# A Mamba block with a quantised projection on one core: the first group's convolutions, half exponentials, dtx and tokens in another order

## The chip, the cores and the metric

The program runs on one core of a Trainium2 chip. The metric is the device time of one execution in microseconds (us), from start to end, lower is better. Engines are named as in the profile: PE multiplies matrices (PEld is its loading of weights), DVE works on vectors, ACT computes functions, POOL is the second, slower elementwise engine, SP issues transfers (DMA). Each engine runs its own instructions strictly in program order and waits at semaphores for the others.

## The reference

Four sequences of 1024 tokens with 128 features go through a Mamba layer in two directions, then a layer norm, a second norm with a ternary-weight projection, and a last norm. Cut to what matters here, one direction is:

```python
xz = h @ W_in.T                       # 128 -> 2 x 256
x, z = xz[..., :256], xz[..., 256:]
x = silu(causal_conv4(x) + conv_b)    # 4 taps, each channel by itself
x_dbl = x @ Wx.T                      # 64 for dt, 16 for B, 16 for C
dt = softplus(x_dbl[..., :64] @ Wdt.T + bdt)
dA  = exp(dt[..., None] * A)          # 256 channels x 16 states
dBx = (dt * x)[..., None] * Bm[:, :, None, :]
hc = dA_t * hc + dBx_t                # over the tokens t, one after the other
y_t = (hc * C_t).sum(states)
out = ((y + x * D) * silu(z)) @ W_out.T
```

All arithmetic is in 32-bit floating point.

## The kernel before

**Groups and units.** The work is cut into 16 groups (4 sequences, 2 directions, 2 chunks of 512 tokens), which follow each other in time. This text is about group 0, from its first scan at 24 us to the first scans of group 1 at 86 us. A group has 16 units, numbered n = 0 to 15, and each unit two halves of 128 rows (32 channels x 4 states) and 512 tokens. Half 2n + e is half e of unit n.

**One half.** ACT computes its factor dA with one exponential (a *half exponential*, line 905). DVE scans it along the 512 tokens (line 1232). The term dBx comes in one of two ways. For most units POOL multiplies the replicated product dtx = dt * x by B for both halves at once (`times_b`, line 620, "B of unit n"). For units 6, 7, 10 and 11 it comes by way of *tokens*: PE transposes dtx so that tokens lie on the partitions (`take_tokens`, line 1590, two calls for each group), ACT scales these transposes by columns of B (`scale_tokens`, line 822, eight instructions for each call, called "tokens" in this text), and PE turns the result back (`turn_tokens`, line 1602, "the turns"). In these units the factor lies in SBUF (`ring`) and the term in a PSUM bank; in the others the factor lies in PSUM.

**Banks.** Both uses share three PSUM banks `da_ps`, half h in bank h mod 3. So a half exponential or a turn for half h waits until half scan h - 3 has ended.

**After the scan.** The states are multiplied by C, for units 2, 3, 8 and 9 of group 0 on POOL (`times_c`, line 643, "C of unit n"), for the others on DVE, two units in one instruction (line 1148), against a bank that PE fills by a broadcast (line 1529). PE then adds the products of two units into `y_ps` (`add_units`, line 1538, "the additions").

**Preparing the next groups.** While group 0 is scanned, the same engines prepare group 1 and part of group 2: PE convolves (line 1458, eight matmuls for 128 channels, all into the bank `pre`), ACT takes the result (line 768) and applies Silu (lines 771 and 773; changing between Exp, Silu and Softplus costs a table load each way), PE makes x_dbl (line 1479), ACT copies it (line 781), PE makes u in two halves (line 1518), ACT takes them ("take u0", "take u1", line 788) and applies Softplus (line 798), POOL multiplies dtx (`times_step`, line 655), and SP's queue replicates dt and dtx over the partitions with 16 DMAs (line 414) for POOL's and ACT's next units.

**What sets the order.** Each engine has a loop over the 16 steps n of a group, written out by hand, in which tables say at which step an extra operation is issued. For group 0 they are these constants, and within one step the order is that of the code: on PE broadcast, turns for unit n + 1, second convolution, x_dbl, u, convolution for the group after next, additions, tokens' transposes; on ACT half exponentials up to the table's entry, second Silu, keeping of carried states, reading of the convolution, the stages of the next group, scaling of tokens; on POOL C of unit n - 1, B of unit n + 4, dtx.

- `FIRST_EXPS_AFTER[n]` (line 51): how many half exponentials ACT has issued when it comes to the rest of step n.
- `SECOND_CONVOLVE` (line 43): PE's step for the second half of group 1's convolution; `SECOND_SILU` and `SECOND_X_DBL`: steps of group 1's Silu (ACT) and x_dbl (PE).
- `FIRST_CONVOLVE`, `FIRST_CONVOLVE_READ` (line 44): PE's steps for the two halves of group 2's convolution, and ACT's step for reading the first of them.
- `FIRST_LATER_STAGES` (line 42): steps of group 1's stages, "dtx" among them, which is POOL's.
- `LATE` (line 45): how many steps later than elsewhere Silu, x_dbl and the first transposes of tokens come.
- `TOKENS_SCALED[0]`: ACT's steps for the first eight tokens of the next group, two each in steps 12 to 15.

The late transposes of group 0's own dtx are issued at PE's step 1, behind anything else of that step.

Of the kernel before, what the change touches and what calls it, by code (L numbers as in the profile page):

```python
# [17 lines left out]
NG = len(GROUPS)  # L18
# [20 lines left out]
CLOSING = {"save": 3, "start sum": 3, "gate": 2, "output": 4, "residual": 5, "mean": 6, "deviation": 6,  # L39
           "scale": 8, "keep": 9, "transpose": 10, "affine": 13, "largest": 15}  # L40

FIRST_LATER_STAGES = {"copy x_dbl": 6, "u0": 6, "take u0": 6, "u1": 7, "take u1": 7, "softplus": 8, "dtx": 9}
SECOND_CONVOLVE, SECOND_SILU, SECOND_X_DBL = 2, 5, 6
FIRST_CONVOLVE, FIRST_CONVOLVE_READ = (8, 8, 10, 10), 9
LATE = {"silu": 4, "x_dbl": 2, "tokens": 2}

EXPS_AFTER = ((2, 4, 6, 8, 10, 14, 14, 16, 18, 24, 24, 24, 26, 28, 30, 32),
              (2, 4, 6, 8, 10, 14, 14, 16, 18, 24, 24, 24, 26, 28, 30, 32),
              (2, 4, 6, 8, 10, 14, 15, 16, 18, 20, 22, 25, 26, 28, 30, 32),
              (2, 4, 6, 8, 10, 12, 14, 16, 18, 24, 24, 25, 26, 28, 30, 32))  # L50
FIRST_EXPS_AFTER = (2, 5, 6, 8, 10, 16, 18, 20, 24, 24, 24, 24, 26, 28, 32, 32)
B_AHEAD = 4
DA_BANKS = 3

# [6 lines left out]
TOKENS_SCALED = (((3, 2), (12, 13, 14, 15)), ((2, 3), (0, 1, 2, 3, 4)))  # L61
# [130 lines left out]
def build(nc, h, w_in, w_out, conv_w_f, conv_b_f, wx_f, wdt_f, bdt_f, alog_f, d_f,  # L192
# [10 lines left out]
    with ExitStack() as ctx:  # L203
        def sb(name, shape, dt=f32):
            return ctx.enter_context(nc.sbuf_tensor(name, shape, dt))
# [37 lines left out]
        dt, dtx = step[:, :, 0, :], step[:, :, 1, :]  # L243
        x_dbl = sb("x_dbl", [P, 2, CHUNK])
# [92 lines left out]
        def following(b, s):  # L337

            return (b, s + 1) if s + 1 < NG else (b + 1, 0)
# [5 lines left out]
        def prepares(prepare, b, s, n, last):  # L345

            nxt = following(b, s)
            if not (last and s == NG - 1):
                for stage, step in (LATER_STAGES if b or s else FIRST_LATER_STAGES).items():
                    if step == n:  # L350
# [6 lines left out]
        def late(b, s, stage):  # L357

            return 0 if b or s else LATE[stage]

# [239 lines left out]
        def _(pool):  # L600
# [73 lines left out]
            def batch(b, first, last):  # L674
                for s in range(NG):
                    group = NG * b + s
                    for n in range(UNITS):
# [5 lines left out]
                        elif not (last and s == NG - 1):  # L683
                            times_b(*following(b, s), n + B_AHEAD - UNITS)
                        if n == (LATER_STAGES if group else FIRST_LATER_STAGES)["dtx"] and not (last and s == NG - 1):
                            times_step(*following(b, s))
# [43 lines left out]
        def _(act):  # L730
# [76 lines left out]
            def scale_tokens(b, s, f, n, order):  # L807

                group = NG * b + s
                quads, slots = order  # L810
                work = [(k, t, i) for k in quads if k in TOKEN_QUADS[s] for t in range(2) for i in range(QUAD)]
                at = slots.index(n)
                for m in range(len(work) * at // len(slots), len(work) * (at + 1) // len(slots)):
                    k, t, i = work[m]
                    if m == 0:
                        act.wait_ge(dtx_t_ps, 2 * group + f + 1)
                        act.wait_ge(b_cols_in[s % 2], 16 * TT * (group // 2 + 1))
                    if f == 0 and t == 0 and i == 0:
                        before_it = last_with(*before(b, s), k)
                        if before_it[0] >= 0:  # L820
                            act.wait_ge(dbx_ps, turned(*before_it, k))
                    nc.scalar.activation(dbx_tok[k][:, 2 * f + t, :, i // NEAR, :, i % NEAR],  # L822
                                         c_ps[:, 1, t * INNER:(t + 1) * INNER].rearrange("p (a d) -> p a d", d=BLOCK), ACT.Identity,
                                         scale=b_cols[:, s % 2, 2 * f + t, QUAD * (k - 3) + i:QUAD * (k - 3) + i + 1]
                                         ).then_inc(tokens_scaled[k], 1)
# [47 lines left out]
            def batch(b, first, last):  # L873
                for s in range(NG):
                    group = NG * b + s
# [3 lines left out]
                    for n in range(UNITS):  # L879
# [74 lines left out]
                                scale_tokens(b, s, f, n, FIRST_TOKENS_SCALED[f])  # L954
                        if group and n in TOKENS_SCALED[1][1]:
                            scale_tokens(b, s, 1, n, TOKENS_SCALED[1])
                        if n in TOKENS_SCALED[0][1] and not (last and s == NG - 1):
                            scale_tokens(*following(b, s), 0, n, TOKENS_SCALED[0])

            act.wait_ge(w_first_ps, 1)  # L960
            nc.scalar.copy(w_first_t, c_ps[:, 1, 0:P]).then_inc(w_first_sb, 1)
# [829 lines left out]
```

## Time and profile before

| | |
|---|---|
| median of 3 runs | 862.47 us (861.67 to 865.72) |
| profiled execution | 865.0 us, its span from first to last instruction 863.1 us |
| DVE busy | 804.3 us (93%) |
| POOL busy | 789.3 us (91%) |
| ACT busy | 655.1 us (76%) |
| PE busy | 637.1 us (74%), mean granted clock 0.899 |

Busy shares are means over the whole span. A row of the timeline gives the start, the busy time, the engine, the line, what was written from what, and a count; in brackets stands how long the engine was idle before it and whose end it waited for. The granted clock is that of PE, as a part of its full speed; it has two levels, 1.2 and 2.4 GHz, so 0.5 is the lower one.

### The profile page before, as it was taken

Reading aid. Unit: us, or ns where it says so; the run is one execution under the profiler, and the core shown is the slowest. Engines: PE = TensorE matmul, PEld = TensorE weight load, DVE = VectorE, ACT = ScalarE, POOL = GpSimd, SP = SyncE. Lnnn points to the kernel's source line nnn. Section 1 sums busy time; section 2 is a strip of 40 time slices with the busy share of each in tenths; the row PEclk is TensorE's granted clock in tenths of the full one; section 3 lists DMA queues with packets and bytes.
Section 4 is the critical chain, followed back from the end, with each engine's and each line's share of the span. In section 5 each row is a group of like instructions: output and inputs, shape, how many; then the busy total and the mean of one; then the engine's idle time right before and its main releaser. Section 6 shows DMA issues by size and latency. Waiting matters only on the chain. (4 is left out here: it accounts for less than half of the span.)

```text
span 863.1 us, 9819 instructions
## 1 busy us (share of the span) xinstructions
PE 637.1 (74%) x2653; PEld 262.7 (30%) x2653; DVE 804.3 (93%) x823; ACT 655.1 (76%) x1151; POOL 789.3 (91%) x401
## 2 busy tenths in 40 slices
PE   8787786958688695868768696877769686658574
PEld 4433232413233141413323131323314132223223
DVE  6778999999999999999989999999999999999976
ACT  4777878877879787977878786978878787975614
POOL 0858999999999999999998999999999999999926
PEclk9898998999989997979899897989989898877798
DMA  3939547654845845673765566485575646576103
GB/s 74 203 88 179 117 98 170 115 132 90 175 110 126 170 98 116 115 165 76 164 157 111 127 119 135 83 176 114 123 169 91 137 99 141 106 154 188 50 0 98
DMA packets 81799, 107.07 MB, mean 124 GB/s; under 512 B 43600, under 2 KB 56912, under 8 KB 81488
## 3 DMA queue, kind: packets, MB, share of 16 engines
q1 hardware_dynamic: 80144, 105.91, 57.7%
q10 hardware_dynamic: 1600, 0.53, 0.2%
q8 instruction: 22, 0.36, 0.2%
q14 instruction: 33, 0.27, 0.1%
HBM read 33.80 MB, written 6.55 MB: 47 GB/s over the span
## 5 line engine op out<-in xcount | busy, mean ns | idle before, releaser
L620 POOL TENSOR_TENSOR ring<-step_rep,bc_rep 128x1024 f32<-128x1024 f32 x190 | 448.0, 2380 | 5.8 <-DMA step_rep<-step 3.6
L905 ACT ACTIVATE da_ps<-step_rep,neg_a 128x512 f32<-128x512 f32 x382 | 255.7, 690 | 93.3 <-DVE ring L1232 90.1
L643 POOL TENSOR_TENSOR ch<-ring,bc_rep 128x1024 f32<-128x1024 f32 x117 | 277.7, 2374 | 18.3 <-PE y_ps L1538 11.1
L1232 DVE TENSOR_TENSOR_SCAN ring<-da_ps,carry,ring 128x512 f32<-128x512 f32 x192 | 232.5, 1264 | 4.5 <-ACT da_ps L905 4.5
L1232 DVE TENSOR_TENSOR_SCAN ring<-da_ps,ring 128x512 f32<-128x512 f32 x192 | 220.4, 1203 | 9.6 <-ACT da_ps L905 6.6
L1538 PE MATMUL y_ps<-ch,stack 128*32 128x512 f32 x1024 | 157.6, 690 | 95.2 <-POOL ch L643 61.1
L822 ACT ACTIVATE dbx_tok<-c_ps,b_cols 128x256 f32<-128x256 f32 x256 | 111.1, 489 | 29.9 <-PE c_ps L1590 29.8
L1148 DVE TENSOR_TENSOR ch<-ring,c_ps 128x2048 f32<-128x2048 f32 x58 | 131.2, 2262 | 0.6 <-issue 0.5
L1529 PE MATMUL c_ps<-x_dbl,select 128*128 128x512 f32 x162 | 98.4, 693 | 37.5 <-DVE ch L1148 30.7
L1458 PE MATMUL pre<-h_t,w_conv 128*128 128x512 f32 x240 | 112.5, 612 | 1.9 <-ACT xs L768 1.9
L1602 PE MATMUL da_ps<-ident,dbx_tok 128*128 128x128 f32 x512 | 77.6, 288 | 25.1 <-DVE ring L1232 23.9
L905 ACT ACTIVATE ring<-step_rep,neg_a 128x512 f32<-128x512 f32 x128 | 83.8, 716 | 0.2
L1602 PEld LDWEIGHTS da_ps<-ident,dbx_tok 128*128 128x128 f32 x512 | 59.4, 147 | 75.5 <-issue 75.1
L1232 DVE TENSOR_TENSOR_SCAN ring<-ring,carry,da_ps 128x512 f32<-128x512 f32 x64 | 77.0, 1258 | 5.7 <-ACT ring L905 4.2
L1232 DVE TENSOR_TENSOR_SCAN ring<-ring,da_ps 128x512 f32<-128x512 f32 x64 | 73.2, 1199 | 9.6 <-PE da_ps L1602 5.4
L1538 PEld LDWEIGHTS y_ps<-ch,stack 128*32 128x32 f32 x1024 | 22.6, 115 | 188.3 <-POOL ch L643 100.3
L1458 PEld LDWEIGHTS pre<-h_t,w_conv 128*128 128x128 f32 x240 | 44.5, 193 | 66.6 <-issue 52.2
L1518 PE MATMUL pre<-x_dbl,wdt_t 128*128 128x512 f32 x62 | 41.5, 756 | 20.1 <-ACT u L788 15.3
L1529 PEld LDWEIGHTS c_ps<-x_dbl,select 128*128 128x128 f32 x162 | 28.7, 210 | 82.8 <-issue 36.6
L1555 PE MATMUL y_ps<-xs,diag_d 128*128 128x512 f32 x64 | 33.4, 635 | 6.7 <-DVE silu_z L1159 6.7
L655 POOL TENSOR_TENSOR step<-step,xs 128x1024 f32<-128x1024 f32 x15 | 35.7, 2377 | 0.3
L1133 DVE TENSOR_TENSOR ch<-ring,c_ps 128x1024 f32<-128x1024 f32 x23 | 27.6, 1200 | 2.7 <-PE c_ps L1529 2.6
(221 smaller groups left out, 629.4 us busy)
## 6 DMA issues: line engine op xcount, KB each, us to landing
step_rep<-step SPq DMA_DIRECT2D x252, 256.0 KB, 5.4
bc_rep<-bc_rows SPq DMA_DIRECT2D x96, 256.0 KB, 4.9
h_res<-in_L_attn_hidden_states SPq DMA_DIRECT2D x4, 512.0 KB, 6.4
x_rows<-xn SPq DMA_DIRECT2D x7, 256.0 KB, 5.6
h_in<-in_L_attn_hidden_states SPq DMA_DIRECT2D x3, 512.0 KB, 6.8
xn_rows<-xhat SPq DMA_DIRECT2D x6, 256.0 KB, 2.0
bc_rep<-x_rows SPq DMA_DIRECT2D x1, 1536.0 KB, 9.3
step_rep<-xn_rows SPq DMA_DIRECT2D x1, 1536.0 KB, 6.9
```

The lines of the kernel that those rows point to most:

```text
L620: nc.gpsimd.tensor_tensor(ring[:, i % RING], dtx_rep[:, r], b_rep[:, s % 2, k, :].unsqueeze(1).to_broadcast([P, 2, CHUNK]), ALU.mult).then ...
L643: nc.gpsimd.tensor_tensor(ch[:, n % CH_RING], ring[:, unit(b, s, n) % RING], c_rep[:, s % 2, k, :].unsqueeze(1).to_broadcast([P, 2, CHUNK] ...
L655: nc.gpsimd.tensor_tensor(dtx, dt, xs[:, s % 2], ALU.mult).then_inc(dtx_ready, 1)
L822: nc.scalar.activation(dbx_tok[k][:, 2 * f + t, :, i // NEAR, :, i % NEAR], c_ps[:, 1, t * INNER:(t + 1) * INNER].rearrange("p (a d) -> p ...
L905: nc.scalar.activation(bank, source, ACT.Exp, scale=neg_a[:, half_of(unit), 2 * (unit % 2) + e, g, k:k + 1]).then_inc(da_ready, 1)
L1148: nc.vector.tensor_tensor(ch[:, n % CH_RING:n % CH_RING + 2].rearrange("p u e t -> p (u e) t"), ring[:, i:i + 2].rearrange("p u e t -> p ( ...
L1232: nc.vector.tensor_tensor_scan(in_scan_order(slot, s), in_scan_order(factor, s), in_scan_order(term, s), initial, ALU.mult, ALU.add).then_ ...
L1458: ins = nc.tensor.matmul(bank, w_conv[:, g, k, a * P:(a + 1) * P], h_t[:, at:at + CHUNK], start=k == 0, stop=k == TAPS - 1)
L1518: nc.tensor.matmul(bank, wdt_t[:, GROUPS[s][0], a, :], x_dbl[:, s % 2, :], start=True, stop=True).then_inc(u_ps, 1)
L1529: nc.tensor.matmul(c_ps[:, 0, :], select[:, quad_of(s, n), :], x_dbl[:, s % 2, :], start=True, stop=True).then_inc(c_ps_ready, 1)
L1538: ins = nc.tensor.matmul(y_ps[column_block(m, e), half_of(m), :], stack[:], ch[:, m % CH_RING, e, :], start=False, stop=place_of(m) == STA ...
L1602: ins = nc.tensor.transpose(da_ps[:, half % DA_BANKS, t * P:(t + 1) * P], dbx_tok[quad_of(s, n)][:, t, at].rearrange("p h d l -> p (h d l) ...
```

## The change

Six constants of group 0 change, and a new one gives the token steps behind it. The second half of group 1's convolution goes from PE's step 2 to step 1, where it stands ahead of the late transposes. The two halves of group 2's convolution go from steps 8 and 10 to 10 and 11, its reading from 9 to 10. POOL multiplies dtx of group 1 at step 8 instead of 9. The first transposes of group 1's dtx are entered one step earlier, and their eight tokens go from steps 12 to 15 (two each) to steps 11 and 12 (four each), ahead of the Silu of group 2 at step 14. Half exponentials: 17 instead of 16 by step 5, 17 instead of 18 by step 6, then 26, 28, 28, 30 instead of 24, 24, 26, 28 by steps 10 to 13.

```diff
-FIRST_LATER_STAGES = {"copy x_dbl": 6, "u0": 6, "take u0": 6, "u1": 7, "take u1": 7, "softplus": 8, "dtx": 9}
-SECOND_CONVOLVE, SECOND_SILU, SECOND_X_DBL = 2, 5, 6
-FIRST_CONVOLVE, FIRST_CONVOLVE_READ = (8, 8, 10, 10), 9
-LATE = {"silu": 4, "x_dbl": 2, "tokens": 2}
+FIRST_LATER_STAGES = {"copy x_dbl": 6, "u0": 6, "take u0": 6, "u1": 7, "take u1": 7, "softplus": 8, "dtx": 8}
+SECOND_CONVOLVE, SECOND_SILU, SECOND_X_DBL = 1, 5, 6
+FIRST_CONVOLVE, FIRST_CONVOLVE_READ = (10, 10, 11, 11), 10
+LATE = {"silu": 4, "x_dbl": 2, "tokens": 1}
+SECOND_TOKENS_SCALED = ((3,), (11, 12))
...
-FIRST_EXPS_AFTER = (2, 5, 6, 8, 10, 16, 18, 20, 24, 24, 24, 24, 26, 28, 32, 32)
+FIRST_EXPS_AFTER = (2, 5, 6, 8, 10, 17, 17, 20, 24, 24, 26, 28, 28, 30, 32, 32)
...
-                        if n in TOKENS_SCALED[0][1] and not (last and s == NG - 1):
-                            scale_tokens(*following(b, s), 0, n, TOKENS_SCALED[0])
+                        next_tokens = TOKENS_SCALED[0] if group else SECOND_TOKENS_SCALED
+                        if n in next_tokens[1] and not (last and s == NG - 1):
+                            scale_tokens(*following(b, s), 0, n, next_tokens)
```

## Rows read from the trace of the kernel before

**Rows 1.** Busy time, share of the span and instructions of each engine, from the page.

```profile
PE 637.1 (74%) x2653; PEld 262.7 (30%) x2653; DVE 804.3 (93%) x823; ACT 655.1 (76%) x1151; POOL 789.3 (91%) x401
```

**Rows 2.** Busy time by stage: length, then PE, PEld, DVE, ACT, POOL; clock, DMA.

```profile
86.00:140.00 54.00, 40.69 (x171) 14.71 (x169) 52.66 (x42) 42.56 (x72) 52.61 (x24) 0.92 0.62 125
```

**Rows 3.** Timeline of DVE, 30 to 105 us: start, busy time, instructions.

```profile
49.08 2.33 DVE L1232 TENSOR_TENSOR_SCAN ring<-ring,da_ps 128x512 f32<-128x512 f32 x2 [2.85 <-PE da_ps L1602]
...
65.67 4.55 DVE L1232 TENSOR_TENSOR_SCAN ring<-ring,da_ps 128x512 f32<-128x512 f32 x4 [2.56 <-PE da_ps L1602]
...
79.99 2.26 DVE L1148 TENSOR_TENSOR ch<-ring,c_ps 128x2048 f32<-128x2048 f32 x1
...
85.81 2.46 DVE L1232 TENSOR_TENSOR_SCAN ring<-da_ps,carry,ring 128x512 f32<-128x512 f32 x2 [1.31 <-ACT da_ps L905]
...
90.67 4.81 DVE L1232 TENSOR_TENSOR_SCAN ring<-da_ps,carry,ring 128x512 f32<-128x512 f32 x4 [0.22 <-ACT da_ps L905]
```

**Rows 4.** Timeline of PE's matmuls, 30 to 100 us.

```profile
37.74 1.09 PE L1590 MATMUL c_ps<-ident,step 128*128 128x128 f32 x4 [3.48 <-ACT dbx_tok L822]
38.62 6.14 PE L1458 MATMUL pre<-h_t,w_conv 128*128 128x512 f32 x8
...
51.26 1.88 PE L1479 MATMUL pre<-xs,w_mix_t 128*128 128x512 f32 x4
56.01 1.12 PE L1518 MATMUL pre<-x_dbl,wdt_t 128*128 128x512 f32 x2 [2.87 <-ACT x_dbl L781]
...
58.26 1.91 PE L1518 MATMUL pre<-x_dbl,wdt_t 128*128 128x512 f32 x2
...
61.42 3.70 PE L1458 MATMUL pre<-h_t,w_conv 128*128 128x512 f32 x8
...
72.36 1.07 PE L1538 MATMUL y_ps<-ch,stack 128*32 128x512 f32 x8
...
82.31 2.08 PE L1529 MATMUL c_ps<-x_dbl,select 128*128 128x512 f32 x2 [5.32 <-DVE ch L1148]
84.18 3.62 PE L1479 MATMUL pre<-xs,wx_rev_t 128*128 128x512 f32 x4
```

**Rows 5.** Stretches with PE's busy time, granted clock, DMA share and GB/s.

```profile
30.00:38.00 8.00, 3.34 (x8) 0.93 0.98 218
38.00:44.00 6.00, 6.00 (x11) 0.52 1.03 227
...
57.00:61.00 4.00, 4.00 (x13) 0.57 0.14 50
...
81.00:88.00 7.00, 5.69 (x10) 0.52 0.97 206
```

**Rows 6.** Timeline of ACT, 30 to 105 us.

```profile
38.87 1.60 ACT L822 ACTIVATE dbx_tok<-c_ps,b_cols 128x256 f32<-128x256 f32 x4
...
44.20 2.59 ACT L905 ACTIVATE ring<-step_rep,neg_a 128x512 f32<-128x512 f32 x4
...
48.69 0.62 ACT L773 ACTIVATE xs<-xs 128x512 f32<-128x512 f32 x1
...
55.38 0.58 ACT L781 COPY x_dbl<-pre 128x512 f32<-128x512 f32 x1
...
60.22 0.69 ACT L788 ACTIVATE u<-pre,bdt 128x512 f32<-128x512 f32 x1 [1.04 <-PE pre L1518]
...
64.66 1.06 ACT L798 ACTIVATE step<-u 128x1024 f32<-128x1024 f32 x1
...
74.05 0.85 ACT L822 ACTIVATE dbx_tok<-c_ps,b_cols 128x256 f32<-128x256 f32 x2 [4.22 <-PE c_ps L1590]
...
89.58 0.49 ACT L822 ACTIVATE dbx_tok<-c_ps,b_cols 128x256 f32<-128x256 f32 x1 [1.16 <-PE c_ps L1590]
```

**Rows 7.** Timeline of POOL, 19 to 110 us.

```profile
68.63 2.34 POOL L643 TENSOR_TENSOR ch<-ring,bc_rep 128x1024 f32<-128x1024 f32 x1
...
95.61 2.37 POOL L643 TENSOR_TENSOR ch<-ring,bc_rep 128x1024 f32<-128x1024 f32 x1
```

## Prediction: the working, the rivals and the chances

> **What bounds the kernel now.** I read the page's busy shares first, then busy time by stage, then the timelines of DVE, PE, ACT and POOL between 30 and 95 us. The page [rows 1] puts DVE at 93% and POOL at 91% of the span. By stage [rows 2] the two are full from 86 us on (52.7 and 52.6 of 54 us), while the first group, before 86 us, has holes in both. So the change can only win or lose in the first group, and its result is the lateness with which the next group gets into step. Nothing after 86 us hangs on a fixed time: when POOL multiplies its second C product of group 1 at 95.61 [rows 7], DVE's scans, which it needs, have just ended at 95.48 [rows 3]. A delay of DVE there goes to POOL and through to the end.
>
> DVE's holes are in [rows 3]. Before unit 6 it waits 2.85 us for turned tokens, before unit 10 2.56 us for the same, and before unit 0 of the next group 1.31 us for exponentials. [Rows 4] tell why: PE convolves from 38.62 for 6.14 us and again from 61.42, each time ahead of the turns. The first one is slow because the granted clock was 0.52 of full speed in 38 to 44 us [rows 5], after PE had stood idle 3.48 us.
>
> **Second convolution ahead of the late transposes.** Its inputs are there when PE falls idle, 3.48 us ahead of the transposes at 37.74 [rows 4], and it fills that time, in which the clock was still nearly full (0.93 over 30 to 38, [rows 5]). Eight matmuls at full clock take 3.70 us (the row at 61.42), so it ends at about 37.8. The transposes waited anyway for ACT's early tokens, up to 37.74: cost nothing up to 0.2 us, covered because ACT takes the late tokens only at 38.87 [rows 6]. If PE ran at half clock there, it would cost 3 us (a rival below). The start of the sum, the two additions and the next broadcast then end by about 42.4, and the turns of unit 6 wait only for the late tokens, ready at 43.1 as before (from 38.87, two times 1.45 us from start to start for four tokens, and two exponentials of 0.63 between), and for half scans 9 and 10 of DVE, which is busy without a hole up to 46.23. The second of these ends two half scans (2.3) earlier, so the turns are there at about 45.8, and DVE goes straight on: unit 6 ends at 48.5 and not at 51.4 [rows 3]. **Gain here 2.9 us.**
>
> **x_dbl copied between half exponentials.** With 17 in place of 16, half exponential 16 stands ahead of the second Silu on ACT. It needs the PSUM bank of scan 13, the end of unit 6. Before, ACT went on to the table load when half exponential 15 was done, at 46.8, and Silu ended 2.5 us later at 49.3 [rows 6]. Now it first waits until 48.5 and takes 0.65 for number 16, so the 2.5 us start at 49.2: xs is ready at 51.7 and not at 49.3. Queued behind it are the carried states and so POOL's product for unit 12, which has slack, and x_dbl on PE. PE has then been idle since about 48.0 (the turns of unit 7 follow half scan 12, which ends at 47.4): 3.7 us. x_dbl took 1.88 at full clock and 3.62 at half (the rows at 51.26 and 84.18 in [rows 4]). Both clocks are seen: idle 3.48 us led to half clock at 38 us, 5.32 us to half clock at 82 us, and even 2.87 us ahead of 56 us was followed by 0.57 in 57 to 61 [rows 4, 5]. I take half: x_dbl ends at 55.4 (53.65 at full). On this the Trainium skill ("TensorE: Matmul & The Clock Gate", section on HAM oscillation) says that a wait between two groups of matmuls sends the engine back to half rate and makes the second group start slow; by it the time would be the 865.9 taken here, and not the 863.0 of the first rival.
>
> So the copy starts at 55.4, as before (55.38), though the exponential ahead of it is gone. The u matmuls at half clock reach ACT 1.96 us after their start (58.26 to 60.22, [rows 4, 6]): take u0 at 58.0. Only then come half exponentials 17, 18, 19 (0.63 each, from four in 2.59): 60.6 with the carried state. DVE, after unit 6 at 48.5, the C product of units 4 and 5 (2.2) and unit 7 (2.3), had the first half of unit 8 done at 54.0, and waits for number 17 until 59.3: **5 us lost, more than unit 6 gave.** take u1 then starts between 60.6 (its matmul back at full clock) and 61.4 (at half). From there to the end of softplus before was 5.5 us (60.22 to 65.72, [rows 6]): the step size dt is ready at t = 66.1 to 66.9, before 65.72; I take **66.5**.
>
> **Third convolution behind the turns.** The turns of units 10 and 11 then follow the scans directly, and the 2.56 us at unit 10 go. DVE goes from unit 9 through 12 without a hole: unit 11 ends at about 69.3, before 70.2. The convolution itself ends 3.7 us after the turns of unit 11, and its reading moves one step later; both are used only by the Silu of group 2, much later. Price nothing; the loads on SP's queue are not touched by it.
>
> **dtx one step earlier on POOL.** POOL now stands at dtx from 55.6 until t, with two products of its own queued behind it that ran ahead of dtx before: C of unit 8 and B of unit 13. At 2.32 us from start to start, the dtx, C 8, B 13 and C 9 end at t + 9.4 = 75.9; before C 9 ended at 70.97 [rows 7]. B of units 14 and 15 and the five B products up to unit 4 of group 1 follow, and end at t + 25.7 = 92.2 instead of 90.9. The loads of the replicated steps, 16 DMAs on SP's queue, start with dtx at about 69 in both cases, and land ahead of their use.
>
> **Tokens ahead of Silu.** The LATE entry moves the transposes from step 12 to 11, but on PE nothing stands between these places, so they still follow the additions of units 8 and 9, which wait for C 9. Before, additions at 72.36 put the first token on ACT at 74.05 [rows 4, 6], 1.7 us later. Now: tokens from t + 11.1. All eight (1.45 per four) now run ahead of half exponentials 28 and 29, where four did before: number 28 is done at t + 14.7. DVE, done with unit 13 by about 76, waits for it. Unit 14 (2.3) and the C product of units 12 and 13 (2.2) end at t + 19.2 = 85.7; before that product ended at 82.25 [rows 3].
>
> From the end of that product hangs PE's broadcast at 82.31, x_dbl of group 2 at half clock, the additions and transposes, ACT's token at 89.58 and the exponentials for unit 1 of group 1, whose scan started at 90.67 after a wait for ACT [rows 3, 4, 6]: 8.42 us in all, and none of it changes, since PE's idle time ahead of the broadcast (6 us instead of 5.3) again means half clock. Removing the Silu from between the tokens and the exponentials of unit 0 (the 1.31 us) is so worth nothing: the next unit waits for another chain.
>
> **Sum.** DVE's start at unit 1 of group 1 moves by t + 19.2 + 8.42 - 90.67 = t - 63.05. With t = 66.5: **+3.45 us**; t from 66.1 to 66.9 gives +3.05 to +3.85. The profiled execution took 865.0 us with a span of 863.1, so 868.5 by it; it lies 2.5 above the median of the runs shown, 862.47, to which I add the same 3.45: **865.9**.
>
> **Rivals.** PE stays at full clock through x_dbl and u. Then take u0 is at 55.5, t = 63.6, and the shift is +0.55: 863.0. For it: the same matmuls were at full clock at 51.26, and 30 to 38 us still had 0.93 with 3.48 us of idle time in it [rows 4, 5]. Against it: the three idle times above, each with half clock behind it. If in addition the 3.4 us that DVE would then be ahead at the end of unit 11 (66.8 against 70.2) survived, it would be 859.1, the lower bound.
>
> The holes of DVE go straight to the end, -2.85 and -2.56: 857.1, faster. Place: units 6 and 10. It decides if ACT and POOL have the exponentials of units 8 and 14 ready all the same, for which t would have to be below 58. For it: DVE is the fullest engine [rows 1]. Against it: ACT's order as above. The Trainium skill ("Perfetto Trace Analysis", section on optimization strategy) says to find the gaps on the most contended engine and to make what ends them come sooner; by that rule alone this would be the time.
>
> The second convolution gets in the way, slower: if it ran at half clock it would take 6.9 us from 34.1, the transposes would end at 42.1 in place of 38.8, and late tokens, exponentials, unit 6 and t would be 3.2 us later: +6.6, 869.1. It decides as soon as the convolution ends behind 37.6. Against it: the clock of 0.93 over 30 to 38 although PE idled there [rows 5].
>
> **How the numbers follow.** Forecast 0.58, full clock 0.20, faster 0.12, in the way 0.10. A measurement of this kernel can tell about 0.5%, 4.3 us, from no change: below 858.2 is faster, above 866.8 slower. Faster is the second rival, 0.12. Slower is the third, 0.10, and 0.12 of the forecast's own 0.58, whose upper end of 866.3 is near the line and whose runs may scatter as those before did (861.67 to 865.72). Same: 0.46 and 0.20, 0.66. The range runs from the lower bound of the first rival, 859.1, to 868.0, the forecast's upper end and 1.7 of scatter; it leaves out the two other rivals, and of these only a part.
>
> **What would show it.** Right: no wait ahead of units 6 and 10; half exponential 16 between 48 and 49.5, and x_dbl behind 51.5 and in 3.6 us; a wait of DVE of about 5 us inside unit 8 and of some us at unit 14; softplus's end at 66 to 67; the token transposes behind C 9. Wrong: softplus ending before 64, or unit 14 without a wait.

## The result, and the profile after

The changed kernel takes 870.72 us (median of 6 runs, 868.27 to 872.88) where the kernel before, on the same chip, takes 864.37 (861.67 to 866.52): a ratio of 1.0072, 95% interval 1.0043 to 1.0100, so it is **slower by 6.2 us** (3.7 to 8.6). Two further comparisons gave 1.0098 (1.0080 to 1.0117) and 1.0070 (1.0047 to 1.0093). The forecast was +3.45 us and 865.9, with a range up to 868.0: the direction is right, the size is not. The profiled execution took 870.29 us, with a span of 868.5.

Below, a difference in us is the ratio less 1, times the median of before in the same comparison.

The busy line of the page of after is the same as that of before [rows 1] within 4 us; by it alone nothing happened:

```profile
PE 641.1 (74%) x2653; PEld 263.5 (30%) x2653; DVE 804.2 (93%) x823; ACT 654.8 (75%) x1151; POOL 789.3 (91%) x401
```

The timeline of DVE after, from unit 6 on (line numbers are one or two higher than before):

```profile
46.92 2.31 DVE L1234 TENSOR_TENSOR_SCAN ring<-ring,da_ps 128x512 f32<-128x512 f32 x2
...
59.30 1.22 DVE L1234 TENSOR_TENSOR_SCAN ring<-da_ps,ring 128x512 f32<-128x512 f32 x1 [4.53 <-ACT da_ps L906]
...
64.86 4.53 DVE L1234 TENSOR_TENSOR_SCAN ring<-ring,da_ps 128x512 f32<-128x512 f32 x4
...
80.87 2.34 DVE L1234 TENSOR_TENSOR_SCAN ring<-da_ps,ring 128x512 f32<-128x512 f32 x2 [4.83 <-ACT da_ps L906]
83.13 2.26 DVE L1150 TENSOR_TENSOR ch<-ring,c_ps 128x2048 f32<-128x2048 f32 x1
...
93.25 4.81 DVE L1234 TENSOR_TENSOR_SCAN ring<-da_ps,carry,ring 128x512 f32<-128x512 f32 x4 [1.09 <-ACT da_ps L906]
...
112.73 2.46 DVE L1234 TENSOR_TENSOR_SCAN ring<-da_ps,carry,ring 128x512 f32<-128x512 f32 x2 [0.42 <-ACT da_ps L906]
...
121.08 4.79 DVE L1234 TENSOR_TENSOR_SCAN ring<-ring,carry,da_ps 128x512 f32<-128x512 f32 x4 [1.34 <-ACT ring L906]
...
455.75 0.69 DVE L1178 TENSOR_TENSOR resid<-pre,h_res 128x512 f32<-128x512 f32 x1 [2.16 <-issue]
```

The waits at units 6 and 10 [rows 3] are gone: 46.92 and 64.86 have none. In their place stand 4.53 us inside unit 8 and 4.83 us at unit 14, both for half exponentials of ACT. This execution started DVE's first C product 0.78 us later than before (38.04 against 37.26, where nothing is changed), so unit 1 of group 1 is later by 93.25 - 90.67 - 0.78 = 1.80 us.

PE's matmuls after, then the stretches with its granted clock (columns: stretch, length, PE's busy time, PEld's, DVE's, ACT's, POOL's, the clock, DMA share, GB/s):

```profile
34.87 3.68 PE L1460 MATMUL pre<-h_t,w_conv 128*128 128x512 f32 x8
...
52.53 3.63 PE L1481 MATMUL pre<-xs,w_mix_t 128*128 128x512 f32 x4 [2.48 <-ACT xs L774]
56.83 1.12 PE L1520 MATMUL pre<-x_dbl,wdt_t 128*128 128x512 f32 x2 [0.68 <-ACT x_dbl L782]
...
66.67 3.60 PE L1460 MATMUL pre<-h_t,w_conv 128*128 128x512 f32 x8
...
85.44 2.08 PE L1531 MATMUL c_ps<-x_dbl,select 128*128 128x512 f32 x2 [6.42 <-DVE ch L1150]
87.31 3.22 PE L1481 MATMUL pre<-xs,wx_rev_t 128*128 128x512 f32 x4
...
106.90 1.82 PE L1540 MATMUL y_ps<-ch,stack 128*32 128x512 f32 x8
108.65 1.97 PE L1604 MATMUL da_ps<-ident,dbx_tok 128*128 128x128 f32 x8
...
452.16 3.50 PE L1575 MATMUL pre<-w_mix_t,silu_z 128*128 128x128 f32 x16
```

```profile
38.00:44.00 6.00, 4.93 (x20) 1.52 (x18) 6.00 (x6) 6.00 (x16) 6.00 (x4) 1.00 1.05 229
50.00:57.00 7.00, 3.85 (x6) 1.35 (x6) 4.76 (x4) 4.53 (x6) 2.34 (x1) 0.76 0.00 0
57.00:61.00 4.00, 4.00 (x16) 1.18 (x17) 1.71 (x2) 3.01 (x6) 0.00 (x0) 1.00 0.05 16
```

The second convolution runs at full clock in 3.68 us, where it took 6.14 at half [rows 4, 5]. x_dbl moved from 51.26 to 52.53 and fell to half clock (3.63 us for 1.88). u is at full clock here (1.12 us, clock 1.00).

ACT and POOL after:

```profile
49.26 0.69 ACT L906 ACTIVATE da_ps<-step_rep,neg_a 128x512 f32<-128x512 f32 x1 [1.76 <-DVE ring L1234]
...
56.19 0.58 ACT L782 COPY x_dbl<-pre 128x512 f32<-128x512 f32 x1 [2.21 <-PE pre L1481]
57.99 0.69 ACT L789 ACTIVATE u<-pre,bdt 128x512 f32<-128x512 f32 x1 [1.22 <-PE pre L1520]
58.58 1.90 ACT L906 ACTIVATE da_ps<-step_rep,neg_a 128x512 f32<-128x512 f32 x3
...
64.94 1.06 ACT L799 ACTIVATE step<-u 128x1024 f32<-128x1024 f32 x1
...
77.21 3.06 ACT L823 ACTIVATE dbx_tok<-c_ps,b_cols 128x256 f32<-128x256 f32 x8 [4.90 <-PE c_ps L1592]
```

```profile
66.08 2.35 POOL L656 TENSOR_TENSOR step<-step,xs 128x1024 f32<-128x1024 f32 x1 [9.62 <-DVE ring L1234]
...
73.01 2.36 POOL L644 TENSOR_TENSOR ch<-ring,bc_rep 128x1024 f32<-128x1024 f32 x1
```

Half exponential 16 waits 1.76 us for DVE's scan (49.26) with the second Silu queued behind it, x_dbl is copied at 56.19, and only behind take u0 come numbers 17 to 19 (58.58), for the first of which DVE stood still. POOL stands at dtx for 9.62 us and ends C of unit 9 at 75.37, behind which the eight tokens follow at 77.21.

**Behind group 0.** The order of the other groups is unchanged, yet the delay does not stay as it is. The table takes the start of one and the same C product of DVE in each profile, less the start of that profile's first C product, less the same difference in the profile of before. Its columns are places in time of before; e8 and e12 are the changed kernel again, e11 is the kernel before again.

| profile | 95.39 | 124.31 | 310.86 | 455.24 | 828.97 |
|---|---|---|---|---|---|
| after | +1.80 | +3.10 | +4.22 | +3.75 | +4.60 |
| e8, the changed kernel | +1.51 | +2.81 | +2.75 | +1.52 | +2.98 |
| e12, the changed kernel | +2.08 | +3.37 | +4.62 | +2.36 | +3.54 |
| e11, the kernel before | -1.21 | -1.22 | -1.36 | -2.93 | -1.51 |

The zero of this table is itself late by 1.2 us. In e11, which is the same kernel, the second convolution took 5.08 us instead of 6.14, and DVE waited 1.58 us ahead of unit 6 instead of 2.85 [rows 3, 4]:

```profile
39.09 5.08 PE L1458 MATMUL pre<-h_t,w_conv 128*128 128x512 f32 x8
```

```profile
48.48 2.33 DVE L1232 TENSOR_TENSOR_SCAN ring<-ring,da_ps 128x512 f32<-128x512 f32 x2 [1.58 <-PE da_ps L1602]
```

Five of the runs below (e10 and e13 to e16) also leave the order unchanged up to this place, and their profiles have 4.65 to 5.25 us and waits of 1.35 to 1.59. So of seven profiles, the one that the prediction was worked out from has by far the longest wait. Over e11 the changed kernel stands at +3.0, +2.7 and +3.3 us at 95.39, and at +6.1, +4.5 and +5.1 at 828.97.

All three profiles of the changed kernel lose another 1.3 us between 95 and 124 us, whichever zero is taken. Before, DVE had these rows there, and PE these:

```profile
109.39 2.43 DVE L1232 TENSOR_TENSOR_SCAN ring<-da_ps,carry,ring 128x512 f32<-128x512 f32 x2
...
117.19 4.79 DVE L1232 TENSOR_TENSOR_SCAN ring<-ring,carry,da_ps 128x512 f32<-128x512 f32 x4 [0.82 <-ACT ring L905]
```

```profile
104.32 1.06 PE L1538 MATMUL y_ps<-ch,stack 128*32 128x512 f32 x8
105.31 1.42 PE L1602 MATMUL da_ps<-ident,dbx_tok 128*128 128x128 f32 x8
...
116.50 1.03 PE L1602 MATMUL da_ps<-ident,dbx_tok 128*128 128x128 f32 x8
```

The additions and turns that took 1.06 and 1.42 us take 1.82 and 1.97 after (106.90 and 108.65), at half clock: 1.31 us more. From there on no row of PE shows idle time until the turns at 116.50, which after stand at 120.38. The additions came 2.58 us later than before, these turns 3.88, so the 1.3 us went through the queue undiminished:

```profile
120.38 1.03 PE L1604 MATMUL da_ps<-ident,dbx_tok 128*128 128x128 f32 x8
```

DVE's scans at 121.08 (117.19 before) need these turns; their row names ACT, whose exponentials had ended at 120.31 already. On the way DVE shows the loss in the waits at 112.73 (0.42, where it had none) and 121.08 (1.34 for 0.82); the remaining 0.4 lies in the scans just ahead of the first. Of the runs below, e6 and e15 have the same additions and turns at half clock and lose 1.29 and 1.24 us there. In e11 and in the other runs except e7 these instructions took 1.06 to 1.07 and 1.42 us, and their profiles gain or lose at most 0.01 between the two columns.

Further on the profiles part from each other: at 452 us PE's products for the output took 3.50 us in after, and DVE, whose addition of the residual needs them, began 0.09 us behind their end after 2.16 us of idle time (the view puts it down to "issue"). In e12 the same instructions took 2.05, and DVE stood idle 0.58. The profile of before has the long wait as well, and e8 and e11 the short one (0.61 and 0.58), so this place lowers the column at 455.24 for e8, e11 and e12 and adds nothing to after:

```profile
455.09 0.69 DVE L1178 TENSOR_TENSOR resid<-pre,h_res 128x512 f32<-128x512 f32 x1 [0.58 <-issue]
```

```profile
451.22 0.69 DVE L1176 TENSOR_TENSOR resid<-pre,h_res 128x512 f32<-128x512 f32 x1 [2.18 <-issue]
```

```profile
452.95 2.05 PE L1575 MATMUL pre<-w_mix_t,silu_z 128*128 128x128 f32 x16
```

### The profile page after: what moved, and what is told of

Read it like the earlier page. It is cut to its first block and busy times, and to the rows that moved or that the text cites. A ratio compares the mean times of both kernels' runs of the same rounds, so it can differ in the third digit from the quotient of the medians.

```text
span 868.5 us, 9819 instructions
## 1 busy us (share of the span) xinstructions
PE 641.1 (74%) x2653; PEld 263.5 (30%) x2653; DVE 804.2 (93%) x823; ACT 654.8 (75%) x1151; POOL 789.3 (91%) x401
## 5 line engine op out<-in xcount | busy, mean ns | idle before, releaser
L1540 PE MATMUL y_ps<-ch,stack 128*32 128x512 f32 x1024 | 159.6, 699 | 95.9 <-POOL ch L644 62.9
L1460 PE MATMUL pre<-h_t,w_conv 128*128 128x512 f32 x240 | 110.0, 601 | 2.5 <-ACT xs L769 1.9
L1460 PEld LDWEIGHTS pre<-h_t,w_conv 128*128 128x128 f32 x240 | 43.5, 189 | 66.1 <-issue 49.7
```

The costliest lines, as they stand in the source:

```text
L1460: ins = nc.tensor.matmul(bank, w_conv[:, g, k, a * P:(a + 1) * P], h_t[:, at:at + CHUNK], start=k == 0, stop=k == TAPS - 1)
L1540: ins = nc.tensor.matmul(y_ps[column_block(m, e), half_of(m), :], stack[:], ch[:, m % CH_RING, e, :], start=False, stop=place_of(m) == STA ...
```

## The experiments

The first question was which edit costs. Three runs undo one edit each, e9 undoes these three together, and e4 and e10 make one edit alone in the kernel before.

**e1.** Half exponential 16 goes back behind the second Silu, the rest of the change stays.

```diff
-FIRST_EXPS_AFTER = (2, 5, 6, 8, 10, 17, 17, 20, ...
+FIRST_EXPS_AFTER = (2, 5, 6, 8, 10, 16, 17, 20, ...
```

> The changed kernel, with half exponential 16 again behind group 1's Silu (16 and 17 instead of 17 and 17 by steps 5 and 6). Theory A (the loss is made in group 0 by ACT's order, and goes to the end): Silu starts at 47.6 instead of 50.0 in the changed kernel's trace, x_dbl follows the turns of unit 7 at full clock (1.9 us instead of 3.6), the copy comes at 52.3 instead of 56.2, DVE's wait of 4.5 us inside unit 8 goes down to about 0.6, softplus ends at 62.2 instead of 66.0, and everything behind it is 3.8 earlier: 866.9. Theory B (most of the loss arises behind group 0, from the third convolution's later place and what hangs on it): the waits change as above but the time stays above 869.

Measured: ratio 1.0014 (1.0000 to 1.0029), +1.2 us, where the whole change costs 6 to 8. x_dbl runs at full clock, its copy starts 4.1 us earlier than in after (each counted from its profile's first C product), and DVE waits 0.44 inside unit 8 instead of 4.53:

```profile
52.32 0.58 ACT L782 COPY x_dbl<-pre 128x512 f32<-128x512 f32 x1
...
61.07 1.06 ACT L799 ACTIVATE step<-u 128x1024 f32<-128x1024 f32 x1
```

By the times, this one exponential ahead of Silu is, with the tokens (e3), the dearest of the edits.

**e2.** POOL multiplies dtx at step 9 again.

```diff
-FIRST_LATER_STAGES = {..., "softplus": 8, "dtx": 8}
+FIRST_LATER_STAGES = {..., "softplus": 8, "dtx": 9}
```

> The changed kernel, with POOL's dtx again at step 9, behind C of unit 8 and B of unit 13. Theory A: C 8 and B 13 run at 60.9 to 65.5, in time in which POOL stood idle, dtx stays at 66.1, C 9 ends at 70.7 instead of 75.4; but the additions now wait for the third convolution, which ends at 74.6, so the tokens start only about 0.9 us earlier, at 76.3, and the time falls by 0.9 to 869.8. If POOL were the engine whose lateness sets the end, its 4.6 us would come through: 866.1. Theory B: no change, 870.7.

Measured: 1.0047 (1.0029 to 1.0065), +4.1 us. The tokens start at 76.50, 9.8 us behind the end of softplus instead of 11.2, and unit 14 waits 3.99 instead of 4.83. In this profile PE did run u at half clock, so dt was ready later, which takes from the gain:

```profile
51.56 3.78 PE L1481 MATMUL pre<-xs,w_mix_t 128*128 128x512 f32 x4 [3.64 <-ACT xs L774]
56.02 2.08 PE L1520 MATMUL pre<-x_dbl,wdt_t 128*128 128x512 f32 x2 [0.68 <-ACT x_dbl L782]
```

**e3.** The tokens go back to steps 12 to 15, two each.

```diff
-LATE = {"silu": 4, "x_dbl": 2, "tokens": 1}
-SECOND_TOKENS_SCALED = ((3,), (11, 12))
+LATE = {"silu": 4, "x_dbl": 2, "tokens": 2}
+SECOND_TOKENS_SCALED = ((3,), (12, 13, 14, 15))
```

> The changed kernel, with the eight first tokens of group 1 again two each in steps 12 to 15, around group 2's Silu, and not four each in steps 11 and 12. Theory A: exponentials 28 and 29 stand behind two tokens instead of eight, so the wait of 4.8 us ahead of unit 14 shrinks by about 2.1, the C product of units 12 and 13 and with it x_dbl of group 2 come 2.1 earlier, and unit 0 of group 1 waits about 1.3 for ACT again; at unit 1 of group 1 some 1.6 to 2.1 remain: 868.6 to 869.1. Theory B: no change, 870.7.

Measured: 1.0017 (0.9997 to 1.0037), +1.5 us, though here too u was at half clock. Unit 14 waits 3.15 us instead of 4.83, and unit 0 of group 1 again 1.98 for exponentials.

In the measure of the table above, e1, e2 and e3 reach 95.39 us at -1.03, +1.37 and +2.13 and stand at -1.04, +1.36 and +2.13 at 124.31: none of them loses the 1.3 us that the changed kernel loses there. In group 0 only e1 gains much, 2.8 us. e3 gets there no earlier than the changed kernel (its dt is 1.6 us later, for the half clock), so where all of its 5.4 us come from is not shown.

**e9.** e1, e2 and e3 together: of the change there remain both convolutions and the other entries of the half exponentials.

> The changed kernel, with half exponential 16 behind Silu, dtx at step 9 and the tokens two each in steps 12 to 15, all three as in the runs that undid one of them. What stays changed are the two convolutions and the earlier half exponentials 24 to 29. If the three undone edits add up (5.9, 2.5 and 4 us less than the changed kernel's 870.9): 858.5. By theory A, the third convolution, which ends at 73.6 in the profile with half exponential 16 back, holds back the additions and with them the tokens (75.2, against 70.2 in the run with the second convolution alone), so that dtx at step 9 gives nothing here and the tokens about 2: 862.5 to 863, 2.5 more than the second convolution alone.

Measured: 0.9961 (0.9938 to 0.9983), -3.4 us. Undone one by one the three edits give back 5.7, 2.8 and 5.4 us of the +6.9 that the three comparisons of the changed kernel average; together they give back 10.3. They cost more than the whole change does. By these sizes they overlap in part, but the intervals, 1.2 to 2 us to either side of each, leave that open.

**e4.** The second convolution alone, in the kernel before.

```diff
-SECOND_CONVOLVE, SECOND_SILU, SECOND_X_DBL = 2, 5, 6
+SECOND_CONVOLVE, SECOND_SILU, SECOND_X_DBL = 1, 5, 6
```

> The kernel before, with only the second half of group 1's convolution at step 1, ahead of the late transposes. Theory A: the wait of 2.85 us ahead of unit 6 goes, Silu is where it was (46.8), x_dbl comes 2 us earlier at full clock, the copy of x_dbl, which stands behind half exponential 17, comes 2.9 earlier, and softplus and all behind it too: 2.9 less than before, 861.5. Theory B: a gain made in group 0 is lost again behind it, and the time stays within 1 us of before.

Measured: 0.9953 (0.9932 to 0.9975), **-4.1 us, faster**. The wait at unit 6 goes, one of 1.59 us at unit 10 stays, and unit 1 of group 1 starts at 86.48 instead of 90.67:

```profile
61.47 4.55 DVE L1232 TENSOR_TENSOR_SCAN ring<-ring,da_ps 128x512 f32<-128x512 f32 x4 [1.59 <-PE da_ps L1602]
...
86.48 4.80 DVE L1232 TENSOR_TENSOR_SCAN ring<-da_ps,carry,ring 128x512 f32<-128x512 f32 x4
```

**e10.** The third convolution alone, in the kernel before.

```diff
-FIRST_CONVOLVE, FIRST_CONVOLVE_READ = (8, 8, 10, 10), 9
+FIRST_CONVOLVE, FIRST_CONVOLVE_READ = (10, 10, 11, 11), 10
```

> The kernel before, with only the third convolution at steps 10 and 11 and its reading at step 10. The wait of 2.56 us ahead of unit 10 goes. By theory A that is worth nothing: the second half of the convolution ends at 73.1 instead of 71.6, the additions and the tokens' transposes come 0.7 later, the first token at 74.8, exponentials 26 and 27 behind it 0.7 later, and the time is 0.7 higher than before, 863.2 against 862.5. If DVE's wait ahead of unit 10 is what costs: 2.6 less, 860.

Measured: 1.0003 (0.9986 to 1.0021), +0.3 us. The wait at unit 10 is gone and comes back at unit 12, for an exponential:

```profile
70.62 2.34 DVE L1232 TENSOR_TENSOR_SCAN ring<-da_ps,ring 128x512 f32<-128x512 f32 x2 [2.31 <-ACT da_ps L905]
```

So "the holes of DVE go straight to the end" falls for unit 10. At unit 6 the edit paid, but there it moved two things at once: in e4 softplus starts 4.1 us earlier than in the profile of before (3.2 earlier than in e11, each counted from the first C product).

**e5 and e6** test the working of unit 8 and of the clock in the changed kernel. e5 lets half exponential 17 go ahead of u too.

```diff
-FIRST_EXPS_AFTER = (2, 5, 6, 8, 10, 17, 17, 20, ...
+FIRST_EXPS_AFTER = (2, 5, 6, 8, 10, 17, 18, 20, ...
```

> The changed kernel, with half exponential 17 ahead of the copy of x_dbl (17 and 18 by steps 5 and 6). DVE's wait of 4.5 to 5.6 us inside unit 8 then goes. Theory A (the end hangs on when the step size dt is ready, and by POOL and the tokens on the exponentials of unit 14): x_dbl itself is not ready before 56.2 and only one of three exponentials goes from behind u0, so softplus ends 0.6 earlier, the wait ahead of unit 14 grows by what unit 8 gave back, and the time is 0.6 lower than that of the changed kernel, 870. Theory C (DVE's wait inside unit 8 is what costs): 4.5 less or more, 866 or below.

Measured: 1.0088 (1.0069 to 1.0108), +7.6 us, no clear gain on the change, which stood at +8.4 in the same comparison (e8). The wait leaves unit 8 and stands at the next C product, for PE's broadcast behind u0:

```profile
60.41 2.29 DVE L1150 TENSOR_TENSOR ch<-ring,c_ps 128x2048 f32<-128x2048 f32 x1 [4.98 <-PE c_ps L1531]
```

So the wait moved and did not go, and e5 does not separate DVE's standing still from the late dt. e6 fills PE's idle time ahead of x_dbl with 20 extra transposes into a free bank, work that the kernel doesn't need.

```diff
                         if first and s == 0 and n == SECOND_X_DBL:
+                            for k in range(20):
+                                nc.tensor.transpose(c_ps[:, 1, k % TT * P:(k % TT + 1) * P], ident[:], ident[:])
                             make_x_dbl(0, 1)
```

> The changed kernel, with 20 transposes of the identity into a free PSUM bank on PE ahead of x_dbl of group 1, in the 2.5 us in which PE waits for Silu; they are extra work and their result is not read. If the half clock behind that wait is a part of the loss: x_dbl takes 1.9 us and not 3.6, the u matmuls 1.1 and not up to 2, the copy comes at 54.5 and not 56.2, softplus ends 1.7 to 2.7 earlier, and so does everything behind it: 868 to 869 against 870.7. If the half clock costs nothing on the path: 870.7. If the transposes themselves run at half clock they end up to 1.8 later than Silu, and nothing is won.

Measured: 1.0059 (1.0036 to 1.0082), +5.1 us, 3.4 less than the change in the same comparison. x_dbl is back at full clock, and softplus starts at 62.62, 1.65 us earlier than in after, counted from the first C product:

```profile
51.85 1.98 PE L1481 MATMUL pre<-xs,w_mix_t 128*128 128x512 f32 x4 [0.55 <-ACT xs L774]
```

Half clock is a part of the cost, but the exponential's wait and the tokens remain.

**e13 to e16** measure the step from 86 us to the end by itself: in the kernel before, DVE repeats its C product of units 12 and 13 of group 0, in part (1.2 us), whole (2.3), both (3.5) or twice (4.6). All else keeps its order. e14:

```diff
+                if isinstance(b, int) and group == 0 and n == 12:
+                    for _ in range(1):
+                        chained(nc.vector.tensor_tensor(ch[:, n % CH_RING:n % CH_RING + 2].rearrange("p u e t -> p (u e) t"),
+                                                ring[:, i:i + 2].rearrange("p u e t -> p (u e) t"),
+                                                c_ps[:, 0, :].unsqueeze(1).to_broadcast([P, 4, CHUNK]), ALU.mult))
                 nc.vector.tensor_tensor(ch[:, n % CH_RING:n % CH_RING + 2]...
```

> The kernel before, with DVE's product with C for unit 12 of group 0 done once more ahead of the pair's own (one instruction of 1.2 us, result unchanged). The order of everything else stays, so this measures alone what a delay of DVE at 80 us costs at the end. Theory P (the prediction's step: a delay at this product goes 1:1 through the broadcast, x_dbl, the additions, the token and the exponentials to unit 1 of group 1, and from there 1:1 to the end): unit 1 of group 1 and the end both 1.2 us later. Theory L (the groups behind give more away once they are late, by the phase in which PE's half clock and ACT's table loads meet them): over 2 us at the end. Theory S (there is slack behind group 0): under 0.6 us.

> The same with the whole product of units 12 and 13 done once more: one instruction of 2.3 us. P: 2.3 us later at unit 1 of group 1 and at the end. L: 3.5 to 4 at the end, with waits of DVE around 110 to 122 us as in the changed kernel. S: under 1.7.

> The same with both extra instructions, 3.5 us, which is the delay that the prediction gave the changed kernel at this place. P: 3.5 us later, so the changed kernel's further 3 us come from its other edits. L: 5 to 7 us, as much as the changed kernel. S: under 2.9.

> The same with the product of the pair done twice more, 4.6 us. P: 4.6 us later. L: 6.5 us or more, or a step and then flat. S: under 4.

| delay put in | at the end, by the ratio | in the profile at 95.39 | at 124.31 | at 455.24 | at 828.97 |
|---|---|---|---|---|---|
| 1.2 (e13) | +1.5 (0.1 to 2.9) | -0.96 | -0.96 | -2.66 | -3.09 |
| 2.3 (e14) | +4.1 (2.5 to 5.9) | +1.29 | +1.28 | +1.14 | +2.93 |
| 3.5 (e15) | +4.0 (2.0 to 6.0) | +1.50 | +2.74 | +0.22 | -0.17 |
| 4.6 (e16) | +4.6 (2.7 to 6.6) | +2.52 | +2.51 | +0.84 | +0.38 |

Summed, 11.6 us of delay cost 14.2: on the mean P holds, a delay passes about 1:1. One by one, the intervals of e13, e15 and e16 hold 1:1 and that of e14 misses it by 0.2; but 2.3, 3.5 and 4.6 us cost the same within their intervals, so the runs don't prove 1:1 for any one delay either. L as a loss that grows with any lateness falls with e16; the times look like its "step and then flat", but the profiles have no step in common. Over e11, whose wait ahead of unit 6 is that of these runs, the delays stand at +0.25, +2.50, +2.71 and +3.73 at 95.39, so up to 1 us of them is given back before that. Behind it the rows show where half clock happens to lie. e15, late by 1.50 at 95 us, loses another 1.24 by 124 as the changed kernel does. e16 is later still and loses nothing: there PE had its half clock earlier, in the instructions from 99.81 on (a broadcast and the product for z), behind which DVE has no wait:

```profile
99.81 1.86 PE L1534 MATMUL c_ps<-x_dbl,select 128*128 128x512 f32 x2 [1.56 <-DVE ch L1133]
101.46 1.91 PE L1436 MATMUL pre<-h_t,w_z_t 128*128 128x512 f32 x2
```

**e8, e11 and e12** repeat the changed kernel twice and the kernel before once; their profiles are in the first table.

> The changed kernel itself, once more, for its size in more executions and for a second profile. By the working of the prediction, with the u matmuls of group 1 at half clock: 3.9 over the kernel before at unit 1 of group 1 and at the end, 867.3 against 863.4. By the first measurement: 6.3 over it, 869.8.

> The changed kernel itself, for a third profile: the two so far were taken at 870.3 and 868.4, where most executions lie near 871. If in those the u matmuls of group 1 run at half clock (in the first profile they did not), unit 1 of group 1 comes at 94.5 and not at 92.7 to 93.3.

> The kernel before itself, for a second profile of it: the first was taken at 865.0, where most executions lie near 862.5. If that difference arises behind group 0 (PE's clock falls at other places), unit 1 of group 1 is reached at 90 to 91 us as before and the groups behind it take 2.5 us less. If it arises in group 0, unit 1 comes 2.5 earlier.

e8 thus measured the size of the first comparison or more, not that of the working. In e12 u ran at full clock, so the 94.5 us did not get their test (unit 1 of group 1 starts at 94.25 there, but the whole profile starts 1.51 us later than before). In the measure of the table, that unit comes 1.5 to 2.1 us later than before in all three profiles. e11 against the kernel before gave 0.9999 (0.9979 to 1.0019); its profile, taken at 864.1 us, reaches unit 1 of group 1 1.2 us earlier than the first, so a part of the difference does lie in group 0. Over 19 executions of the changed kernel in the three comparisons the mean granted clock is 0.888, over 101 of the kernel before 0.894. Among those 101 the time falls by 2.35 us for each 0.01 of clock (a fitted line, correlation -0.68), so some 1.5 us of the loss goes with the lower clock; that is a relation and no proof of cause.

**e7** is the order that these findings suggest: second convolution ahead, three quarters of the third one behind the turns of units 10 and 11, exponential 16 where it was, the free time of ACT filled further back; dtx and tokens as before.

```diff
-SECOND_CONVOLVE, SECOND_SILU, SECOND_X_DBL = 2, 5, 6
-FIRST_CONVOLVE, FIRST_CONVOLVE_READ = (8, 8, 10, 10), 9
+SECOND_CONVOLVE, SECOND_SILU, SECOND_X_DBL = 1, 5, 6
+FIRST_CONVOLVE, FIRST_CONVOLVE_READ = (8, 10, 11, 11), 10
-FIRST_EXPS_AFTER = (2, 5, 6, 8, 10, 16, 18, 20, 24, 24, 24, 24, 26, 28, 32, 32)
+FIRST_EXPS_AFTER = (2, 5, 6, 8, 10, 16, 18, 20, 24, 24, 25, 28, 30, 31, 32, 32)
```

> The kernel before, with the second convolution at step 1, a quarter of the third convolution at step 8 and the rest at steps 10 and 11, its reading at step 10, dtx and tokens at their old steps, and the half exponentials 24 to 30 earlier (25, 28, 30, 31 by steps 10 to 13), so that 26 to 29 stand ahead of the tokens. From the run with the second convolution alone (860.1): the wait of 1.6 us ahead of unit 10 goes, that of 0.7 ahead of unit 13 goes, and unit 14 need not wait for tokens. The C product of units 12 and 13 ends 2.5 earlier, and by theory A the time is 857.6. By theory B (what group 0 gives is lost behind it): about 860.

Measured: 858.1 us, ratio 0.9950 (0.9932 to 0.9968), -4.3 us: faster than both kernels. No wait is left at units 6, 8, 10, 12 and 14 (unit 0 of group 1 still waits 1.87), and unit 1 of group 1 starts 6.7 us earlier than in the profile of before:

```profile
59.71 4.53 DVE L1232 TENSOR_TENSOR_SCAN ring<-ring,da_ps 128x512 f32<-128x512 f32 x4
...
83.96 4.80 DVE L1232 TENSOR_TENSOR_SCAN ring<-da_ps,carry,ring 128x512 f32<-128x512 f32 x4
```

Against e4, which makes one of its edits, the two intervals overlap: what the rest of e7 adds at the end is not settled.

## Why the prediction was right and wrong

Times of after are given here less its later start of 0.78 us; those of e8 and e12 less 0.51 and 1.51.

- **Second convolution.** Said: 3.70 us at full clock, ending at 37.8, and no wait ahead of unit 6. Shown: 3.68 us, ending at 37.77, no wait. In the table's measure DVE's next C product is 2.97 us earlier, for the 2.9 said. But that is the gain over one profile. In the six others with the old order the wait ahead of unit 6 is 1.35 to 1.59 us and not 2.85, so over any of these the gain was priced some 1.3 us too high.
- **x_dbl and the copy.** Said: half clock, 55.4. Shown: half clock (3.63 us), 55.41; e6, with PE's idle time filled, ran the same matmuls in 1.98 us. On the row at 52.53, behind 2.48 us of idle time, the Trainium skill ("TensorE: Matmul & The Clock Gate", section on HAM oscillation) has the rule that a long enough wait between groups of matmuls starts the second group slow. This row agrees; the first u product of before doesn't, which ran at full clock (1.12 us at 56.01, [rows 4]) behind 2.87 us. The prediction counted that wait among those with half clock behind it, but only what followed that product was slow.
- **u and t.** Said: half clock, dt ready at 66.1 to 66.9, taken as 66.5. Shown: full clock in after, e8 and e12, and dt at 65.2 in after and some 65.0 in the others, a miss of 1.3 to 1.5 us. In e2, e3 and e5 u was at half clock, and in e2 and e3 dt was ready at 66.9 in the same measure, so both ends occur.
- **Unit 8 and unit 14.** Said: about 5 us and some us, both for ACT. Shown: 4.53 and 4.83.
- **Third convolution.** Priced at nothing; alone it measured +0.3 us (-1.2 to 1.8).
- **dtx and tokens.** Said: C 9 ends at t + 9.4, tokens from t + 11.1, the C product of units 12 and 13 ends at t + 19.2, and the 8.42 us from there to unit 1 of group 1 do not change. Shown, with t at 66.00 in the rows of after: 75.37 (t + 9.4), 77.21 (t + 11.2), 85.39 (t + 19.4), and then 7.86 us (7.75 in e8, 8.11 in e12 and in e11). The shift of unit 1, t - 63.05, gives +2.2 for t = 65.2; the row gives +1.80.
- **From there to the end: the step that failed.** "A delay of DVE there goes to POOL and through to the end", and with it that 3.45 us is the whole sum; what happens behind group 0 was put at nothing. Over the profile of before the three profiles arrive at group 1 with +1.5 to +2.1, over e11 with +2.7 to +3.3. That the second is near the 3.45 said is luck: dt came 1.3 us earlier than said, and the gain at unit 6 was priced 1.3 us too high. By either zero they then lose 1.5 to 3.1 us more up to 829 us: 1.3 between 95 and 124 in each of them, from additions and turns at half clock and the queue of PE behind them, and 0.2 to 1.8 at places that differ from one execution to the next. The whole measured 6.2, 8.4 and 6.1 us instead of 3.45. The range allowed 1.7 us of scatter above the forecast's upper end; by their middle values, the delays of known size come out at the end as anything from no more to 1.8 more, with intervals of 1.4 to 2 us to either side.
- **Still open.** Delays of 2.3 to 4.6 us alone cost 4.0 to 4.6; the changed kernel, which is about as late as they are at 95 us in its profiles, costs 6 to 8. The profiles account for some 5 us: the times of the three of the changed kernel average 869.6, those of the two of before 864.6. Whether the rest is u at half clock in more of the other executions, or further losses behind group 0, no run here separates.
- **The rivals.** The first, full clock through x_dbl and u, came half: u ran at full clock and x_dbl did not. "The holes go straight to the end" rested on a rule of the Trainium skill ("Perfetto Trace Analysis", section on optimization strategy), to find the gaps of the most contended engine and bring what ends them forward. e4 agrees in its direction (the edit that closes the gap at unit 6 was worth 4.1 us, more than the gap), e10 doesn't (closing the one at unit 10 was worth nothing). "The second convolution in the way" came to nothing: the clock was full there.

## What to carry to other kernels

An instruction moved ahead on an in-order engine brings its wait along: ask what it needs and when that comes, since half exponential 16, 0.69 us long, held up Silu, x_dbl, dt and the tokens and cost some 5.7 us, where the second convolution could win 4.1. Judge a hole by the chain that is latest behind it and not by its length, and try edits of one bundle alone: here one was worth 4 us, one nothing, and three lost 10 together. Don't forecast what a long, unchanged rest of a program makes of a delay to better than some 2 us; put a delay of known size at the place and measure it. And take a second profile of the kernel before: the wait that carried the first gain was 2.85 us in the one at hand and at most 1.59 in six others.

## What the runs showed of the hardware that was not expected

The same instructions in the same order, behind the same idle time of PE, ran at different clocks in different executions. The second convolution of the old order stood behind 3.48 or 3.49 us of idle time and four transposes in all seven profiles, and took 6.14 us in one and 4.65 to 5.25 in six. The first u product, behind 2.87 us in before and 2.86 in e11, took 1.12 us in the one and 1.82 in the other.

In the changed order, the u product 0.68 us behind x_dbl ran at full clock in after, e8 and e12 and at half in e2, e3 and e5. The first three had 2.27 to 2.62 us of idle time ahead of x_dbl, which took 3.36 to 3.63 us; the others had 2.69 to 3.64, and x_dbl took 3.78 in each. The idle time thus sorts these six, but 2.62 and 2.69 lie close together and no run varied it alone.

And where the half clock falls decides its price: additions and turns at half clock from 106.90 us on cost DVE 1.3 us, a broadcast and the product for z at half clock from 99.81 on (e16) cost it nothing.
